# A decoder layer on one core: 128-column scores, a split step projection, a doubled context and new instruction orders

## The chip, the core and the metric

The kernel runs on one core of a Trainium2 chip. A core has five engines that work side by side and meet only at semaphores: TensorE (PE, with its weight loads as PEld), ScalarE (ACT), VectorE (DVE), GpSimd (POOL) and SyncE (SP), whose queue issues the DMAs here. The metric is the device time of one execution in microseconds (us), and the smaller the better.

## What is computed

The reference is one decoder layer over 128 sequences of 64 tokens with 128 features: a Mamba block, cross attention with 16 heads of 8 features, and a mixture of 8 experts of which each token takes 2, each followed by a residual and a layer norm. Cut to what matters:

```python
x_conv = silu(conv(x_in) + conv_b)
dt_lo, Bm, Cm = split(x_conv @ W_xp.T)
dt = softplus(dt_lo @ W_dt.T + b_dt)
h = exp(dt * A) * h + dt * Bm * x_conv          # a scan over the tokens, 16 states
y = ((h @ Cm) + x_conv * D) * silu(z)
x = layernorm(x + y @ W_out.T)
scores = (wq(x) heads) @ (wk(ctx) heads) / sqrt(8)   # 64 x 64 for each sequence and head
x = layernorm(x + softmax(scores) @ wv(ctx) @ Wo.T + bo)
out = layernorm(x + sum over 2 chosen experts of w_e * (gelu(x @ W1_e) @ W2_e + b2_e))
```

## The kernel before, in words

The tokens are cut into 16 chunks of 512 (`TOK`), which are 8 sequences or 4 tiles of 128 tokens. A chunk passes through six stages in six successive iterations (`START`): X (convolution), F (the projections of B, C and the step), S (the scan), A (attention), M (router and most experts), O (the last experts and the output). So one iteration works on up to six chunks, iterations -1 to 3 fill the pipeline, 4 to 13 are a loop of two iterations a pass, and 14 to 19 drain it. Each engine has its own `iteration`, an order written out by hand, in which calls for a stage without a chunk drop out. An engine takes its instructions in that order and waits at each for its semaphores, so a late one holds up everything behind it.

The names that matter:

- PSUM. `a_ps` is two banks for attention and convolution, handed on in the order `A_ORDER`, each user waiting (`wait_bank_read`) until the one before was read. `f_ps` is one bank for `xp`, `dt0`, `dt1`, `z0`, `z1` and the odd hidden units, in the order `F_ORDER`. `h_ps0` holds the even hidden units, `y_ps` the expert outputs, `b_ps` the broadcast of one state's B row, `in_ps` the scan input.
- Step (stage F). `x_proj` on PE (L563) makes 104 rows: B, C and the low-rank step. `low_copy` on ACT (L934) copies C and the step's rows into `att`, `split_b` on DVE (L1363, L1365) rounds B and keeps its rest, so that a one-pass `F32R` matmul of both parts loses nothing. `dt_proj` (L572) is a plain fp32 matmul for each of two halves; ACT takes Relu and Abs of it with the bias (`softplus_part`, L952), then Exp and Ln. `add_dt` (L1393) adds the two parts on DVE, `make_du` (L1397) multiplies by `xc`, each for two halves.
- Scan (stage S). For each of 16 states: a broadcast on PE (L580), `scan_input` on DVE (L1347), two decays on ACT (L834), the scan on DVE (L1354), a product and an add on POOL (L1544, L1553). C rows come by DMA into a ring of four, the scan's states lie in a ring of three.
- Attention (stage A). The output of the Mamba block is added to `xtok`, the residual loaded by DMA (`add_x1`, L1376). For tile t and half u, `scores` (L425) runs four matmuls of 64 columns by 256, two sequences s by two head groups g; the even sequence fills PSUM rows 0 to 63, the odd one 64 to 127. DVE takes the maximum and subtracts it (L1271, L1273), ACT takes Exp, PE transposes (L436), ACT copies, `values` (L451) multiplies, `normalise` (L1283, L1285) divides. `v_proj` (L489) projects each sequence of the context twice, into both PSUM halves. `k_part`, `q_part` and `v_part` on ACT mask heads.
- Experts. `hidden(u)` (L390 to L392) is three one-pass matmuls for one of 32 hidden units, `gelu(u)` (L843) on ACT, `project(e, t)` (L400) a quarter of an expert's second matmul, `combine(e)` (L1338) on DVE weighs and adds it.
- ACT reloads a function table (1.28 us) when it changes between Exp, Gelu, Silu and Ln. `skip_term` (L939) starts `ysum` with `xc * D`, on ACT.

Of the kernel before, what the change touches and what calls it, by code (L numbers as in the profile page):

```python
# [10 lines left out]
P = 128  # L11
# [15 lines left out]
for _name, _w in [("conv_w", HALVES * NCONV), ("conv_b", HALVES), ("b_dt", HALVES), ("skip_d", HALVES),  # L27
# [26 lines left out]
           "z0", "z1", "h17", "h19", "h21", "h23"]  # L54
ODD_AFTER_OTHER = [1, 9, 17]
# [6 lines left out]
NF = 3  # L62
LATE_HIDDEN = 24
STAGE = {n: "M" for n in OF_M} | {n: "X" for n in OF_X} | {n: "A" for n in OF_A}\
    | {"xp": "F", "dt0": "F", "dt1": "F", "z0": "S", "z1": "S"}\
# [3 lines left out]
def decoder_layer(nc, x_t, x_tok, ctx_t, params, w1, w2, out):  # L69
# [4 lines left out]
    with ctx:  # L74
# [15 lines left out]
        select_r = sb("select_r", [P, NSTATE], F32R)  # L90
        qscale = sb("qscale", [P, 8])
        kbias = sb("kbias", [P, 4])
        bo = sb("bo", [P, D])
# [17 lines left out]
        xtok = sb("xtok", [P, NT, D])  # L111
        ctxs = sb("ctxs", [P, TOK])
        x1 = sb("x1", [P, NT, D])
        x1t = sb("x1t", [P, TOK])
        qm = sb("qm", [P, 4, TOK // 2])
# [21 lines left out]
        comb_t, low, c_part = x1t[0:NEXP], att_cols[64:104], att_cols[80:96]  # L137
# [7 lines left out]
        b2_pad = pc("w_in", P, 2 * P)  # L145
        comb = pc("w_in", 0, 2 * NT * NEXP).rearrange("p (q t e) -> p q t e", q=2, t=NT)
# [12 lines left out]
        diag_done, spread_done, taps_done = sem("tap_diagonals"), sem("tap_rows_spread"), sem("taps_scaled")  # L159
        x_filled = sem("x_half_filled")  # L160
# [3 lines left out]
        low_done = sem("low_rows_copied")  # L164
        split_done = sem("b_split_step")
        sp_parts = sem("softplus_parts")
# [39 lines left out]
        def at(chunk, per, k):  # L206
# [12 lines left out]
                "xp": (split_done, 2, 2), "dt0": (sp_parts, 4, 2), "dt1": (sp_parts, 4, 4),  # L219
# [15 lines left out]

        spread_ps = [a_bank("x0"), a_ps[1 - bank("x0")]]
# [19 lines left out]
        def m_count(c, name):  # L256
            return at(c, len(OF_M), OF_M.index(name) + 1)

# [26 lines left out]
        SETUP_DVE = 18  # L285
# [5 lines left out]
        def _(sp):  # L291
            sp.dma_start(par[:], params).then_inc(par_in, 16)
            sp.dma_start(xt[:, 0, :], x_t[0]).then_inc(xt_in, 16)
            sp.dma_start(ctxs[:], ctx_t[0]).then_inc(ctx_in, 16)
            sp.dma_start(xtok[:], x_tok[0]).then_inc(xtok_in, 16)
# [12 lines left out]
            def load_xtok(A):  # L308
                if A + 1 < CHUNKS:
                    sp.wait_ge(x1_added, at(A, 1, 1))  # L310
                    sp.dma_start(xtok[:], x_tok[A + 1]).then_inc(xtok_in, 16)

            def load_ctx(A):
                if A + 1 < CHUNKS:
                    sp.wait_ge(a_filled, a_count(A, LAST_OF_CTX))
                    sp.dma_start(ctxs[:], ctx_t[A + 1]).then_inc(ctx_in, 16)
# [6 lines left out]
            def store_c(F, p):  # L323
                sp.wait_ge(low_done, at(F, 1, 1))
# [6 lines left out]
            def iteration(it, p):  # L331
# [7 lines left out]
                if A is not None:  # L339
                    load_xtok(A)  # L340
                if S is not None:
# [7 lines left out]
                    load_c(S, 1 - p, 13)  # L349
                    load_xt(S, it, p)  # L350
                    load_c(S, 1 - p, 14)
# [4 lines left out]
                if F is not None:  # L356
                    load_c(F, p, 0)
                    load_c(F, p, 1)
                    load_c(F, p, 2)
                if O is not None:  # L360
                    store_out(O, p)
                if F is not None:
                    load_c(F, p, 3)
            for it in range(min(START.values()), CHUNKS + max(START.values())):
# [5 lines left out]
        def _(pe):  # L370
# [3 lines left out]
            for h in range(HALVES):  # L374
# [3 lines left out]
            pe.matmul(f_ps[:, 0:D], pc("bv").to_broadcast([P, P]), pc("wo"), start=True, stop=False)  # L378
            pe.matmul(f_ps[:, 0:D], ones_row, pc("bo_row", rows=1), start=False, stop=True)\
                .then_inc(setup["pe"], 1)  # L380

# [31 lines left out]
            def scores(it, c, t, u):  # L413
# [1270 lines left out]
```

## Time and profile before

| what | us |
| --- | --- |
| median of 3 runs (1757.12 to 1758.22) | 1758.2 |
| the profiled execution | 1758.14 |
| its span on the core | 1756.4 |
| one iteration in the loop, in turn | 98.8, 100.7 |

The profile gives, for one execution, the busy time of each engine, windows of the span, the instructions in order of time with the idle time before them, groups of equal instructions with their mean, and the chain of work that ended last, followed back from the end. Times of a row are us from the start of the span. In a timeline a row "x16" merges 16 neighbours. A matmul's own duration holds its pipeline, so neighbours overlap, and the time from one start to the next is the better price; the chain has such times.

### The profile page before, as it was taken

To read this page: it belongs to the slowest core of one execution; us is meant where nothing else is said; L and a number is where in the kernel's file an instruction comes from. 1 tells how busy PE (TensorE), PEld (TensorE's weight loads), DVE (VectorE), ACT (ScalarE), POOL (GpSimd) and SP (SyncE) were. 2 spreads that over 40 slices of the span, in tenths; PEclk is the share of its full clock that TensorE was granted. 3 is DMA by queue.
4 is the path that set the end of the run, shared out by engine and by line. 5 is a ranking of instruction groups with operands and counts; after the bars stand their busy time and mean duration, and the time that the engine had idled before them with its cause. 6 is when DMAs were issued, how large, how long until landed. Compare 5 with 4: busy or idle time off the path is not lost.

```text
span 1756.4 us, 32093 instructions
## 1 busy us (share of the span) xinstructions
PE 1600.7 (91%) x11432; PEld 1206.0 (69%) x11432; DVE 1504.0 (86%) x2284; ACT 1510.0 (86%) x2313; POOL 1346.4 (77%) x743
## 2 busy tenths in 40 slices
PE   6467589999999999999999999999999998999997
PEld 2134367777777777777777777777777776777876
DVE  6899999999989898898989899898989999994321
ACT  5556589999999999999999999999999998987652
POOL 1999888797979789697978879796978978893000
PEclk9567899999999999999999999999999999999999
DMA  4212011121111111121211112111112111110000
GB/s 167 67 37 85 30 61 55 50 67 44 61 45 52 52 62 62 44 61 44 67 32 66 57 52 70 40 62 49 62 36 62 61 50 61 43 55 1 7 1 13
DMA packets 47194, 91.88 MB, mean 52 GB/s; under 512 B 5424, under 2 KB 5424, under 8 KB 46768
## 3 DMA queue, kind: packets, MB, share of 16 engines
q1 hardware_dynamic: 47024, 89.66, 15.6%
q8 instruction: 102, 1.67, 0.4%
q14 instruction: 68, 0.56, 0.1%
HBM read 84.92 MB, written 4.72 MB: 51 GB/s over the span
## 4 chain that ended last, share of the span: by engine, by line
ACT 33%; PE 31%; DVE 15%; issue 13%; POOL 7%; ACTq 0%; DVEq 0%; POOLq 0%
PE y_ps L400 10%; ACT hid L843 6%; ACT decay L834 5%; DVE state L1354 4%; ACT L834 4%; ACT L843 4%; DVE in_ps L1347 4%; POOL state L1544 4%; PE a_ps L425 3%; POOL ysum L1553 3%; DVE du L1397 3%; PE a_ps L549 3%; PE h_ps L390 3%; PE h_ps L392 2%; ACT x L849 2%
## 5 line engine op out<-in xcount | busy, mean ns | idle before, releaser
L1544 POOL TENSOR_TENSOR state<-state,c_all 128x1024 f32<-128x1024 f32 x256 | 629.4, 2464 | 172.1 <-DVE state L1354 170.0
L1553 POOL TENSOR_TENSOR ysum<-ysum,state 128x1024 f32<-128x1024 f32 x256 | 616.0, 2406 | 21.7 <-POOL state L1544 0.9
L1354 DVE TENSOR_TENSOR_SCAN state<-decay,in_ps 128x1024 f32<-128x1024 f32 x256 | 584.4, 2283 | 31.4 <-ACT decay L834 10.3
L400 PEld LDWEIGHTS y_ps<-w2s,hid 128*128 128x128 f32 x4096 | 492.1, 192 | 56.2 <-issue 33.2
L400 PE MATMUL y_ps<-w2s,hid 128*128 128x128 f32 x4096 | 514.4, 277 | 9.2 <-DVE acc L1338 8.1
L834 ACT ACTIVATE decay<-dt,par 128x504 f32<-128x504 f32 x512 | 336.3, 705 | 23.3 <-DVE state L1354 22.0
L1347 DVE TENSOR_TENSOR in_ps<-b_ps,du 128x1024 f32<-128x1024 f32 x256 | 313.4, 1224 | 33.4 <-PE b_ps L580 30.2
L843 ACT ACTIVATE hid<-h_ps,par 128x512 f32<-128x512 f32 x256 | 177.0, 691 | 80.0 <-PE h_ps L392 78.2
L580 PE MATMUL b_ps<-bc,select_r 128*128 128x512 f32 x256 | 145.2, 567 | 60.3 <-DVE in_ps L1347 53.2
L843 ACT ACTIVATE hid<-f_ps,par 128x512 f32<-128x512 f32 x256 | 177.2, 692 | 6.6 <-PE f_ps L392 5.8
L1338 DVE SCALAR_TENSOR_TENSOR acc<-y_ps,par,acc 128x128 f32<-128x128 f32 x448 | 124.6, 341 | 63.2 <-PE y_ps L400 63.2
L1533 POOL TENSOR_TENSOR ln_rs<-ln_mv,eps 128x4 f32<-128x4 f32 x48 | 9.8, 203 | 197.5 <-DVE ln_mv L1264 197.4
L843 ACT ACT_TABLE_LOAD x102 | 130.9, 1283 | 8.6 <-PE h_ps L392 6.8
L425 PE MATMUL a_ps<-km,qm 128*64 128x256 f32 x1024 | 131.1, 393 | 3.9 <-DVE probs L1273 2.0
L834 ACT ACT_TABLE_LOAD x102 | 130.9, 1283 | 1.8
L390 PE MATMUL h_ps<-x2t_hi,w_hi 128*128 128x512 f32 x256 | 121.9, 476 | 11.3 <-ACT hid L843 4.8
L549 PE MATMUL a_ps<-xt,w_tap 128*128 128x512 f32 (+3 forms) x256 | 126.5, 622 | 0.7 <-DMA xt<-x_t 0.6
L580 PEld LDWEIGHTS b_ps<-bc,select_r 128*128 128x128 f32 x256 | 51.1, 200 | 110.4 <-DVE in_ps L1347 70.9
L390 PE MATMUL f_ps<-x2t_hi,w_hi 128*128 128x512 f32 x256 | 108.4, 424 | 0.5 <-ACT hid L843 0.2
L425 PEld LDWEIGHTS a_ps<-km,qm 128*64 128x64 f32 x1024 | 67.7, 139 | 56.8 <-issue 15.4
L391 PE MATMUL f_ps<-x2t_hi,w_lo 128*128 128x512 f32 x256 | 101.8, 398 | 0.0
L391 PE MATMUL h_ps<-x2t_hi,w_lo 128*128 128x512 f32 x256 | 101.7, 397 | 0.0
(137 smaller groups left out, 2646.2 us busy)
## 6 DMA issues: line engine op xcount, KB each, us to landing
c_all<-c_rows SPq DMA_DIRECT2D x256, 256.0 KB, 3.2
xt<-x_t SPq DMA_DIRECT2D x16, 256.0 KB, 3.7
ctxs<-ctx_t SPq DMA_DIRECT2D x16, 256.0 KB, 4.2
xtok<-x_tok SPq DMA_DIRECT2D x16, 256.0 KB, 4.2
out<-acc SPq DMA_DIRECT2D x16, 256.0 KB, 3.4
hid<-w SPq DMA_DIRECT2D x1, 2048.0 KB, 9.7
w2s<-w SPq DMA_DIRECT2D x1, 2048.0 KB, 14.1
par<-params SPq DMA_DIRECT2D x1, 1005.5 KB, 4.8
```

Of the source, the lines that this page charges most:

```text
L390: pe.matmul(h_ps[u % 2][:], w_hi, x2t_hi[:], start=True, stop=False)
L391: pe.matmul(h_ps[u % 2][:], w_lo, x2t_hi[:], start=False, stop=False)
L400: mm = pe.matmul(y_ps[:, t * P:(t + 1) * P], hid[:, u % HID_RING, t * P:(t + 1) * P], w2s[:, u * D:(u + 1) * D], start=j == 0, stop=j == H ...
L425: mm = pe.matmul(a_bank(name)[s * SEQ:(s + 1) * SEQ, g * 256:(g + 1) * 256], q, k, start=True, stop=True)
L549: mm = pe.matmul(o, w_tap[:, h, k, :], x, start=sh == 0, stop=sh == NCONV - 1)
L580: pe.matmul(b_ps[:], select_r[:, n:n + 1].to_broadcast([P, P]), bc[:, q, :], start=True, stop=True).then_inc(b_ready, 1)
L834: act.activation(per_seq(decay[:, n % DECAY_RING, h, :])[:, :, 1:], per_seq(dt[:, q, h, :])[:, :, 1:], ACT.Exp, scale=neg_a[:, h * NSTATE ...
L843: act.activation(hid[:, u % HID_RING, :], h_ps[u % 2][:], ACT.Gelu_apprx_tanh, bias=pc("b1", u, u + 1)).then_inc(gelu_done, 1)
L1347: dve.tensor_tensor(in_ps[:], b_ps[:].unsqueeze(1).to_broadcast([P, HALVES, TOK]), du[:, q], ALU.mult)\
L1354: dve.tensor_tensor_scan(state_of(S, n).rearrange("p h t -> p (h t)"), decay[:, n % DECAY_RING].rearrange("p h t -> p (h t)"), in_ps[:].re ...
L1544: pool.tensor_tensor(h, h, c_all[:, n % C_RING, :].unsqueeze(1).to_broadcast([P, HALVES, TOK]), ALU.mult).then_inc(prod_done, 1)
L1553: pool.tensor_tensor(ysum[:, q], ysum[:, q], state_of(S, n), ALU.add).then_inc(add_done, 1)
```

## The change

1. *Scores over 128 columns.* `qm` puts the two head groups of one sequence side by side, so a matmul has 128 columns and fills all PSUM rows; two run in a call and not four. `scores(t, u)` now means sequence 2t+u, and `values` reads the transposed probabilities accordingly.
2. *Doubled context.* Two DMAs write each sequence of the context twice into `ctxs`, so that `v_proj` runs once for both PSUM halves. One row of 64 tokens is one piece of 256 bytes.
3. *Step projection in one split pass, run twice.* `split_b` rounds and splits the step's rows along with B; the weights (`w_dt_r`, with the bias in two rows) are built at the start by extra matmuls and small DVE instructions. `dt_proj` is one `F32R` matmul. It runs once for `softplus_abs` on ACT and again (`dr0`, `dr1`) for `add_dt` on DVE, which takes max(x, 0) out of PSUM and adds the Ln part. The Relu pass on ACT is gone. `low_copy` becomes `c_copy` with 32 rows.
4. *Residual loaded into x1.* `xtok` is gone, `x1` is loaded after the second residual add.
5. *One wide du.* `make_du` is one instruction of 1024 columns.
6. *Orders.* All hand-written orders are new, with orders of their own for iterations 0 and 1. Small tiles move into space of `par`, and the clearing of `decay` moves from DVE to POOL.

The core of the diff, cut:

```diff
-           "z0", "z1", "h17", "h19", "h21", "h23"]
-ODD_AFTER_OTHER = [1, 9, 17]
+           "z0", "z1", "h17", "h19", "dr0", "dr1", "h21", "h23"]
+ODD_AFTER_OTHER = [1, 9, 17, 21]
...
-            sp.dma_start(ctxs[:], ctx_t[0]).then_inc(ctx_in, 16)
-            sp.dma_start(xtok[:], x_tok[0]).then_inc(xtok_in, 16)
+            for r in range(2):
+                sp.dma_start(ctxs[:, :, r, :], ctx_t[0].rearrange("p (b t) -> p b t", b=NB)).then_inc(ctx_in, 16)
+            sp.dma_start(x1[:], x_tok[0]).then_inc(xtok_in, 16)
...
             def load_xtok(A):
...
-                    sp.wait_ge(x1_added, at(A, 1, 1))
-                    sp.dma_start(xtok[:], x_tok[A + 1]).then_inc(xtok_in, 16)
+                    sp.wait_ge(x2_added, at(A, 1, 1))
+                    sp.dma_start(x1[:], x_tok[A + 1]).then_inc(xtok_in, 16)
...
+            pe.wait_ge(spread_step, 8)
+            pe.matmul(f_ps[:, 0:E_IN], spread[:, 0], pc("w_dt_rows"), start=True, stop=False)
+            pe.matmul(f_ps[:, 0:P], spread[:, 1], ident, start=False, stop=False)
+            pe.matmul(f_ps[:, P:E_IN], spread[:, 2], ident, start=False, stop=True).then_inc(setup["pe"], 1)
...
                 for g in range(2):
-                    for s in range(2):
-                        q = qm[:, 2 * u + g, (t % 2) * P + s * SEQ:(t % 2) * P + (s + 1) * SEQ]
-                        k = km[:, :, t * P + s * SEQ:t * P + (s + 1) * SEQ]
-                        mm = pe.matmul(a_bank(name)[s * SEQ:(s + 1) * SEQ, g * 256:(g + 1) * 256],
-                                       q, k, start=True, stop=True)
+                    b = 2 * t + u
+                    mm = pe.matmul(a_bank(name)[:, g * 256:(g + 1) * 256],
+                                   qm[:, g, b % 4].rearrange("p g t -> p (g t)"), km[:, :, b * SEQ:(b + 1) * SEQ],
+                                   start=True, stop=True)
...
-                    for r in range(2):
-                        mm = pe.matmul(a_bank(name)[r * SEQ:(r + 1) * SEQ, k * P:(k + 1) * P],
-                                       ctxs[:, b * SEQ:(b + 1) * SEQ], pc("wv"), start=True, stop=True)
+                    mm = pe.matmul(a_bank(name)[:, k * P:(k + 1) * P], ctxs[:, b].rearrange("p r t -> p (r t)"),
+                                   pc("wv"), start=True, stop=True)
...
-            def dt_proj(it, F, h):
-                wait_bank_read(pe, it, f"dt{h}")
-                if h == 0:
-                    pe.wait_ge(low_done, at(F, 1, 1))
-                pe.matmul(f_ps[:], pc("w_dt_rows", h * P, (h + 1) * P),
-                          att_cols, start=True, stop=True).then_inc(f_filled, 1)
+            def dt_proj(it, F, q, h, again):
+                wait_bank_read(pe, it, f"dr{h}" if again else f"dt{h}")
+                if not again and h == 0:
+                    pe.wait_ge(split_done, at(F, 2, 2))
+                pe.matmul(f_ps[:], w_dt_r[:, h * P:(h + 1) * P], bc[:, q, :], start=True, stop=True).then_inc(f_filled, 1)
...
-                dve.tensor_copy(bc[0:48, p, :], f_ps[0:48, :]).then_inc(split_done, 1)
+                dve.tensor_copy(bc[0:104, p, :], f_ps[0:104, :]).then_inc(split_done, 1)
...
             def add_dt(F, p, h):
                 dve.wait_ge(sp_ln, at(F, 2, h + 1))
-                dve.tensor_tensor(dt[:, p, h, :], dt[:, p, h, :], du[:, p, h, :], ALU.add).then_inc(dt_done, 1)
+                dve.wait_ge(f_filled, f_count(F, f"dr{h}"))
+                dve.scalar_tensor_tensor(dt[:, p, h, :], f_ps[:], 0.0, du[:, p, h, :], ALU.max, ALU.add)\
+                    .then_inc(dt_done, 1)
...
-                dve.tensor_tensor(du[:, p, h, :], dt[:, p, h, :], xc[:, p, h, :], ALU.mult).then_inc(du_done, 1)
+                dve.tensor_tensor(du[:, p], dt[:, p], xc[:, p], ALU.mult).then_inc(du_done, 2)
```

Of the orders, the stretches of the loop that the steps below speak of (b is a broadcast, h a hidden unit, p a quarter of `project`, pt a transpose of probabilities, pv the values, x a conv tap, in a scan input):

```text
PE before   ... pt11, b10, h12, h13, h14, pv1, sc20, b2, sc21, sc30, h15, sc31, b11 ...
PE after    ... pt11, h12, h13, b10, h14, pv1, sc20, b2, sc21, sc30, b11, h15, sc31 ...
PE before   ... h18, b13, h19, x03, x02, x01, b14, p32, x00, pv3, p33, h20, h21, att, h22, h23, b15 ...
PE after    ... h18, b13, h19, pt31, x03, x02, b14, p32, x01, p33, x00, dr0, pv3, dr1, h20, h21, att, h22, h23, x13, b15 ...
DVE before  ... scan 12, add_dt 0, in 13, add_dt 1, scan 13, du, du, in 14, normalise 3, scan 14, combine 3, in 15 ...
DVE after   ... scan 12, in 13, scan 13, in 14, combine 3, add_dt 0, add_dt 1, normalise 3, scan 14, du, in 15 ...
ACT before  ... gelu 18, skip, x copy, gelu 19, 20, 21, skip, gelu 22, 23, decay 15, att copy, decays 0 to 2, silu ...
ACT after   ... gelu 18, 19, x copy, gelu 20, 21, att copy, gelu 22, 23, decay 15, decay 0, skip, skip, decays 0 to 2, silu ...
```

On ACT the table changes keep their number. On SP the loads of `x1` go to the end of an iteration and the store of the output ahead of C rows 1 to 3; on POOL the bias add `bias_x1` goes behind product 9.

## Rows read from the trace of the kernel before

**Rows 1.** Page, part 1: busy time, share and instructions of each engine

```profile
PE 1600.7 (91%) x11432; PEld 1206.0 (69%) x11432; DVE 1504.0 (86%) x2284; ACT 1510.0 (86%) x2313; POOL 1346.4 (77%) x743
```

**Rows 2.** Windows: stretch, its length, busy us (instructions) by engine, TensorE clock, DMA share, GB/s

```profile
36.00:126.00 90.00, 44.57 (x102) 19.97 (x101) 79.83 (x55) 51.06 (x78) 85.08 (x36) 0.60 0.16 50
...
381.00:479.80 98.80, 96.37 (x715) 74.05 (x714) 92.03 (x142) 94.65 (x146) 84.36 (x47) 1.00 0.17 55
479.80:580.50 100.70, 96.76 (x715) 74.15 (x714) 92.17 (x142) 95.13 (x146) 84.30 (x47) 1.00 0.16 54
```

**Rows 3.** Timeline of DVE, 376 to 480 us: start, us, engine, line, operation, [idle before]

```profile
376.62 1.23 DVE L1347 TENSOR_TENSOR in_ps<-b_ps,du 128x1024 f32<-128x1024 f32 x1 [0.49 <-PE b_ps L580]
...
381.04 3.43 DVE L1397 TENSOR_TENSOR du<-dt,xc 128x512 f32<-128x512 f32 x2
...
409.30 0.19 DVE L1295 COPY probs_t<-a_ps 128x32 f32<-128x32 f32 x1 [1.86 <-PE a_ps L512]
```

**Rows 4.** Timeline of ACT, 384 to 484 us

```profile
385.85 0.71 ACT L939 ACTIVATE ysum<-xc,par 128x512 f32<-128x512 f32 x1
...
388.30 0.69 ACT L843 ACTIVATE hid<-f_ps,par 128x512 f32<-128x512 f32 x1
...
390.92 0.58 ACT L898 ACTIVATE x1t<-a_ps 128x512 f32<-128x512 f32 x1
391.40 3.74 ACT L834 ACTIVATE decay<-dt,par 128x504 f32<-128x504 f32 x6
...
402.06 0.69 ACT L843 ACTIVATE hid<-h_ps,par 128x512 f32<-128x512 f32 x1
...
454.64 0.69 ACT L843 ACTIVATE hid<-h_ps,par 128x512 f32<-128x512 f32 x1 [0.35 <-PE h_ps L392]
```

**Rows 5.** Timeline of PE, 384 to 484 us

```profile
386.24 0.63 PE L527 MATMUL a_ps<-par,att 128*128 128x128 f32 x4 [1.01 <-DVE att L1285]
...
451.67 0.50 PE L580 MATMUL b_ps<-bc,select_r 128*128 128x512 f32 x1 [0.48 <-DVE in_ps L1347]
```

**Rows 6.** Groups by line and form: count, busy us, mean ns, idle before

```profile
L1544 POOL TENSOR_TENSOR state<-state,c_all 128x1024 f32<-128x1024 f32 x256 | 629.4, 2464 | 172.1 <-DVE state L1354 170.0
...
L425 PE MATMUL a_ps<-km,qm 128*64 128x256 f32 x1024 | 131.1, 393 | 3.9 <-DVE probs L1273 2.0 <-issue 1.6
...
L1397 DVE TENSOR_TENSOR du<-dt,xc 128x512 f32<-128x512 f32 x32 | 52.7, 1687 | 0.0
...
L1393 DVE TENSOR_TENSOR dt<-dt,du 128x512 f32<-128x512 f32 x32 | 39.1, 1224 | 8.6 <-ACT du L961 8.6
...
L1371 DVE TENSOR_TENSOR ysum<-ysum,gz 128x1024 f32<-128x1024 f32 x16 | 22.9, 1434 | 3.0 <-POOL ysum L1553 3.0
...
L952 ACT ACTIVATE dt<-f_ps,par 128x512 f32<-128x512 f32 x32 | 21.4, 670 | 9.6 <-PE f_ps L572 9.5
...
L1376 DVE TENSOR_TENSOR x<-a_ps,xtok 128x512 f32<-128x512 f32 x16 | 10.7, 669 | 1.9 <-PE a_ps L463 1.9
```

**Rows 7.** Chain that ended last, 381 to 480.5 us: start, us, what

```profile
387.56 0.23 PE f_ps L390
...
431.26 1.88 PE a_ps L425 x16
433.14 0.42 PE b_ps L580
433.56 0.89 PE y_ps L400 x8
434.45 0.86 PE f_ps L572 x2
```

**Rows 8.** Page, part 6: DMA issues, size, median us to landing

```profile
ctxs<-ctx_t SPq DMA_DIRECT2D x16, 256.0 KB, 4.2
```

**Rows 9.** Timeline of PE, 9 to 14 us

```profile
10.90 0.64 PE L378 MATMUL f_ps<-par 128*128 128x128 f32 x2
```

**Rows 10.** Timeline of POOL, 39 to 200 us

```profile
191.37 2.37 POOL L1544 TENSOR_TENSOR state<-state,c_all 128x1024 f32<-128x1024 f32 x1 [1.75 <-DVE state L1354]
```

More of the change, by code:

```diff
@@ L257, in m_count, with f_count @@
             return at(c, len(OF_M), OF_M.index(name) + 1)
+        def f_count(c, name):
+            return at(c, NF, ("xp", "dt0", "dt1", "dr0", "dr1").index(name) + 1)
         def y_count(c, name):
@@ L468, in k_proj @@
             def k_proj(it, A):
-                pe.wait_ge(ctx_in, at(A, 16, 16))
+                pe.wait_ge(ctx_in, at(A, 32, 32))
                 wait_bank_read(pe, it, "k")
-                pe.matmul(a_bank("k")[:], pc("wk"), ctxs[:], start=True, stop=True).then_inc(a_filled, 1)
+                pe.matmul(a_bank("k")[:], pc("wk"), ctxs[:, :, 0, :], start=True, stop=True).then_inc(a_filled, 1)
             def q_proj(it, c, half):
@@ L1063, in iteration @@
                         gelu(M, 3)
+                        gelu(M, 4)
                     if A is not None:
@@ L1113, in iteration @@
                         ln_scale(O, 2, acc[:, p], 1)
-                    if M is not None:
-                        gelu(M, 10)
                     if A is not None:
@@ L1118, in iteration @@
                     if M is not None:
+                        gelu(M, 10)
                         gelu(M, 11)
@@ L1401, in iteration @@
                 F, S, A, M, O = (c.get(x) for x in "FSAMO")
-                if S is not None:
-                    scan_input(S, 1 - p, 0)
-                    scan(S, 0)
-                    scan_input(S, 1 - p, 1)
-                if O is not None:
-                    combine(O, p, 5)
-                if S is not None:
-                    scan(S, 1)
-                if A is not None:
-                    gate(A, p)
-                if S is not None:
-                    scan_input(S, 1 - p, 2)
@@ L1429, in iteration @@
-                if F is not None:
-                    split_b(F, p)
-                if S is not None:
-                    scan(S, 4)
-                if O is not None:
-                    combine(O, p, 7)
-                if M is not None:
-                    weigh_experts(M, 1 - p)
-                if O is not None:
-                    ln_stats(O, 2, acc[:, p], acc_done, y_count(O, "e7"))
-                if S is not None:
-                    scan_input(S, 1 - p, 5)
-                    scan(S, 5)
@@ L1472, in iteration @@
-                if A is not None:
-                    shift(A, 2, 1)
-                    shift(A, 3, 0)
-                if S is not None:
-                    scan(S, 10)
-                if A is not None:
-                    shift(A, 3, 1)
-                if S is not None:
-                    scan_input(S, 1 - p, 11)
-                    scan(S, 11)
-                if M is not None:
-                    combine(M, 1 - p, 2)
-                if A is not None:
-                    normalise(A, 2, F)
@@ L1486, in iteration @@
-                if S is not None:
-                    scan_input(S, 1 - p, 12)
-                    scan(S, 12)
-                if F is not None:
-                    add_dt(F, p, 0)
-                if S is not None:
-                    scan_input(S, 1 - p, 13)
-                if F is not None:
-                    add_dt(F, p, 1)
-                if S is not None:
-                    scan(S, 13)
-                if F is not None:
-                    make_du(F, p, 0)
-                    make_du(F, p, 1)
@@ L1596, in iteration @@
                     add(S, 1 - p, 7)
+                    add(S, 1 - p, 8)
+                    product(S, 9)
                 if A is not None:
@@ L1599, in iteration @@
                 if S is not None:
-                    add(S, 1 - p, 8)
-                    product(S, 9)
                     add(S, 1 - p, 9)
```

1028 lines of the change are left out of this document (655 added, 373 removed).

## The prediction

> **What bounds the kernel now.** I read the page's shares first [rows 1]: TensorE (PE) 91%, ScalarE (ACT) and VectorE (DVE) 86%, GpSimd (POOL) 77%. Such averages decide nothing, because the run is a pipeline that fills and drains. So I cut it into stretches [rows 2]. While the first chunk is scanned (36 to 126 us), POOL is busy 85.1 of 90 us: it multiplies and adds the scan's states, and nothing else is near its limit. In the full loop one iteration takes 98.8 or 100.7 us in turn; PE is busy 96.4, ACT 94.7 and DVE 92.0 of the 98.8. Three engines lie within 7% of the period, so taking work off one of them shortens the loop only if the hand-overs follow.
>
> Then I followed one period through the timelines. From the first gelu of an iteration (402.06 [rows 4]) ACT sets the pace of PE up to the router's logits, for which DVE waits 1.86 us [rows 3]. From there DVE works almost without a gap to the softplus sum `add_dt` and to `make_du`, 3.43 us for its two halves [rows 3]. Behind them stands `normalise` of the last tile, for which PE waits 1.01 us [rows 5]. PE then feeds gelus 22 and 23, and from the end of gelu 23 (388.30 + 0.69 = 388.99) ACT works in one piece of 13.07 us to the next 402.06 [rows 4]. That circle is what the change has to shorten.
>
> **The change, part by part** (per chunk; iterations 3 to 15, 13 of them, carry nearly the full load).
>
> *Scores over 128 columns.* 1024 score instructions with 131.1 us of busy time [rows 6] become 512. That looks like a half and is not: 512 columns of fp32 are two instructions in 0.86 us, so 256 columns cost 0.215 an instruction, and sixteen in a row would take 3.44; they took 1.88 [rows 7]. The two 64-wide halves already run side by side. Afterwards eight instructions take 8 x 0.215 = 1.72: 0.16 less for each of four pairs of calls, 0.65 a chunk. The broadcast right behind such a group took 0.42, where a one-pass matmul of its size takes 0.23 [rows 7]; the other 0.19 I leave out of the sum. The Trainium skill (TensorEngine Tiling (Array Packing), "Key Properties") says that a change of tiling mode drains the engine. By that rule the 0.19 is the drain and goes with it; with four groups PE's saving below would be 2.5 and not 1.7.
>
> *Value projection, doubled context.* Pairs of 64-wide matmuls become single ones; by the same reckoning they save 0 to 0.3, and I take 0.2. The context is loaded twice, in pieces of 256 bytes. It lands in 4.2 us today [rows 8]; it is issued late in an iteration and read some 25 us later, so I cost it at nothing, and that gap is its cover. Only state 15's C row is queued behind it, and POOL has three products and three adds of about 2.4 [rows 6] ahead of that row. Were the cover gone, it would be a POOL stall of the load's own 4 us or more.
>
> *Step projection.* Two fp32 projections of 0.86 become four one-pass matmuls of 0.23 [rows 7]: 1.72 - 0.92 = 0.8 less. PE together: 0.65 + 0.2 + 0.8, about 1.7. ACT loses two Relu passes of 0.67 [rows 6], 1.34. The cast in `split_b` takes 104 partitions and not 48, at the same 512 columns; an add over all 128 partitions takes 0.67 [rows 6], so it can't grow. The projection waits for that split as it did, since both use `f_ps`. `add_dt` reads PSUM and one SBUF operand; today it reads two from SBUF and takes 1.22 in the mean, where the residual add of that size out of PSUM takes 0.67 [rows 6]: 1.1 less on DVE. The price is a hand-over: `dr0`, `add_dt` 0, `dr1`, `add_dt` 1 and hidden unit 21 use the bank `f_ps` in turn. Behind `add_dt` on DVE stand `normalise` 3 (PE's attention transpose waits for it) and scan 14 (POOL); behind `dr1` on PE stands hidden unit 20 (ACT).
>
> *One wide du.* Two halves cost 2 x 1.69; the gating multiply has the wide size and operands and costs 1.43 in the mean [rows 6]. Bounds: 1.43, or with a POOL product of 2.4 to wait for, 3.8. I take 1.43, since `make_du` now follows a scan as the gate does: 1.9 less. The Trainium skill (SBUF — State Buffer, "Who interferes with whom") lets a VectorE instruction with two SBUF inputs and a GpSimd one that reads SBUF exclude each other. By that rule the slow end stays possible for du and its saving would turn into 0.4 lost, while `add_dt` is out of the contest.
>
> *Residual loaded into x1.* On SP its DMA moves from behind state 5's row to the end of the iteration and waits for the second residual add. Behind it stands the store of the C rows, due some 20 us later; the first residual add also comes only after the router. Cost nothing. The store of the output moves ahead of three row loads, its own wait over by then. POOL's bias add moves behind product 9, and nothing needs it before the second residual add.
>
> *Orders.* Three moves matter. (1) Broadcast 10 stood ahead of hidden unit 12 on PE and waited 0.48 for DVE [rows 5]; it now stands behind unit 13. Unit 12 then starts 1.5 earlier, of which 0.5 is DVE's, whose score reductions stop waiting for PE. ACT waited for these units (0.35 ahead of gelu 14 [rows 4]) and works without a gap from there to gelu 16, which lets unit 18 and broadcast 13 go on PE. So broadcast 13, for which DVE waits 0.49 [rows 3], comes about 1.5 earlier. (2) `normalise` 3 now precedes `make_du`. Stepping PE, DVE and ACT through the new order from there, with 0.86 for a conv tap (two instructions of 512 columns) and 0.89 for a quarter of a projection [rows 7]: `combine` 3 waits for the last quarter, `add_dt` 1 waits about 0.6 for `dr1`, unit 21 about 0.3 for `add_dt` 1, and gelu 23 ends 1.4 earlier than now. (3) The two skip terms, 0.71 each [rows 4], stood between gelus, in time in which ACT waited for PE. They move behind gelu 23, into ACT's gapless piece; the attention copy of 0.58 leaves it [rows 4]. Neighbours overlap by 0.1 (the copy starts at 390.92, the next at 391.40), so the piece grows by 2 x 0.61 - 0.48, about 0.75.
>
> **Sum.** Loop: -1.4 + 0.75 = -0.65 an iteration, x 13 = -8.5. Start: six more fp32 instructions stand on PE ahead of the first conv tap; two there took 0.64 [rows 9], so about 2, up to 4 with the time between them, and 0.7 for DVE's longer set-up; the first chunk's step, alone on its engines, loses two Relus and gets 1.2 back from them: +1.5. Iteration 1 stays POOL's: -0.3. In iteration 2 POOL waited 1.75 for scan 14, which stood behind du [rows 10]: -2. Drain, one chunk's attention: -1. Together -10.3. The profiled execution took 1758.14 (span 1756.4 and 1.74 around it) and the median is 1758.2: so about 1748.
>
> **Rivals.**
> - *The relief passes through whole*: if PE's total and not the circle is the bound, each iteration loses 1.7: 13 x 1.7 + 2 = 24, 1734. For it: PE busy 96.4 of 98.8. Against: part of that is matmuls that stand waiting, and the circle crosses all engines.
> - *Eaten at the boundary*: gelu 23 comes only some 0.75 earlier, which goes back into ACT's longer piece; the loop is unchanged, 1757. This is also the case where the scores and the step hardly do what the change says.
> - *Slower, the shared bank*: if gelu 16 is no earlier, DVE gets to `combine` 3 no sooner than now, and the hand-over on `f_ps` stands whole ahead of the attention transpose. Stepped so, gelu 23 is 0.4 later, and with the 0.75 it is +1.15 an iteration: 13 x 1.15 - 2 = +13, 1771. It decides when less than about 0.85 of advance reaches broadcast 13. For it: PE has no gap from unit 18 on, so `dr0` can't come early. Against: DVE's 3 us less.
>
> **Chances.** Forecast 0.43 (1739 to 1754), whole relief 0.20, unchanged 0.15, slower 0.22. A measurement of this kernel can tell about 0.2% (3.5 us) from no change. Faster 0.63, same 0.15, slower 0.22. The range runs from 1729, below the second case by the open start and drain, to 1768, which leaves out the worse half of the last one.
>
> **What would show it.** A pair of score calls at 1.72 (right) or near 0.95 (then the halves had not run together). `add_dt` near 0.7, none long; `make_du` near 1.4. ACT's piece from gelu 23 to the next first gelu near 13.8. A wait of some 0.6 between the two `add_dt`, and none of POOL for scan 14 in iteration 2. Periods near 98.1 and 100. The forecast is wrong if the period is over 99, with PE or DVE idle at `f_ps` by over 1 us, or if a context or C row is late.

## The result and the profile after

| | before | after |
| --- | --- | --- |
| median, us | 1757.7 (6 runs, 1753.8 to 1758.7) | 1749.6 (6 runs, 1749.0 to 1751.2) |
| profiled execution, its span | 1758.14, 1756.4 | 1750.06, 1748.3 |
| start to the router's copy `x2t` of iteration 3 | 202.45 | 198.42 |
| iteration 3 (copy to copy) | 101.89 | 102.38 |
| iterations 4 to 15, mean | 99.71 | 99.22 |
| from the copy of iteration 16 to the end | 255.5 | 256.9 |

The ratio is 0.996, with a 95% interval from 0.9949 to 0.9971: faster by 0.4%. The forecast was 1748. The span is 8.1 shorter: 4.0 of it before iteration 3, 5.4 in iterations 3 to 15, and 1.4 given back in the drain. The forecast had -0.8, -8.5 and -1. So a sum with three wrong parts came out near the right time: the start brought 3.2 more than forecast and the loop 3.1 less, and that these two made up for each other was luck.

Page, part 1, after, and the windows for the same stretches as [rows 2] (length, busy us by engine, TensorE clock, DMA share, GB/s):

```profile
PE 1578.0 (90%) x10670; PEld 1246.3 (71%) x10670; DVE 1457.7 (83%) x2282; ACT 1497.6 (86%) x2284; POOL 1343.2 (77%) x744
```

```profile
36.00:126.00 90.00, 39.52 (x84) 19.56 (x84) 75.16 (x53) 52.77 (x78) 85.56 (x38) 0.60 0.18 50
300.80:399.20 98.40, 95.13 (x668) 76.22 (x667) 88.86 (x141) 93.77 (x145) 83.89 (x47) 1.00 0.18 57
399.20:499.70 100.50, 95.37 (x664) 76.79 (x663) 88.64 (x141) 94.06 (x144) 84.96 (x47) 0.98 0.19 57
```

PE lost 22.7 us of busy time and DVE 46.3 against [rows 1]; the span lost 8.1. The rival "the relief passes through whole" (1734) is refuted by these lines.

Groups by line and form, after (count, busy us, mean ns, idle before), the answer to [rows 6]:

```profile
L437 PE MATMUL a_ps<-km,qm 128*128 128x256 f32 x512 | 134.5, 396 | 8.8 <-DVE probs L1456 6.9 <-issue 1.6
...
L1577 DVE SCALAR_TENSOR_TENSOR dt<-f_ps,du 128x512 f32<-128x512 f32 x32 | 22.1, 691 | 20.7 <-PE f_ps L587 15.2 <-ACT du L1059 5.6
L1582 DVE TENSOR_TENSOR du<-dt,xc 128x1024 f32<-128x1024 f32 x16 | 21.5, 1346 | 0.1
```

Half as many score instructions have the same busy time (134.5 for 131.1): the halves had indeed run side by side. In the records of the trace before, two such halves start 0.007 us apart (431.189 and 431.196). `add_dt` takes 0.69 and `make_du` 1.35 in the mean. The new idle time stands ahead of `add_dt`: 15.2 us of waiting for PE.

Timeline of DVE after, around `add_dt`, and of ACT, the answers to [rows 3] and [rows 4]:

```profile
371.73 1.23 DVE L1530 TENSOR_TENSOR in_ps<-b_ps,du 128x1024 f32<-128x1024 f32 x1 [1.47 <-PE b_ps L594]
...
377.40 1.13 DVE L1521 SCALAR_TENSOR_TENSOR acc<-y_ps,par,acc 128x128 f32<-128x128 f32 x4 [0.76 <-PE y_ps L414]
...
379.94 0.69 DVE L1577 SCALAR_TENSOR_TENSOR dt<-f_ps,du 128x512 f32<-128x512 f32 x1 [0.78 <-PE f_ps L587]
...
383.23 1.20 DVE L1582 TENSOR_TENSOR du<-dt,xc 128x1024 f32<-128x1024 f32 x1
```

```profile
380.56 0.69 ACT L943 ACTIVATE hid<-h_ps,par 128x512 f32<-128x512 f32 x1 [1.72 <-PE h_ps L406]
...
383.52 0.69 ACT L943 ACTIVATE hid<-f_ps,par 128x512 f32<-128x512 f32 x1
...
386.74 1.32 ACT L1040 ACTIVATE ysum<-xc,par 128x512 f32<-128x512 f32 x2
...
398.02 0.69 ACT L943 ACTIVATE hid<-h_ps,par 128x512 f32<-128x512 f32 x1
```

DVE, which worked almost without a gap here before (0.49 ahead of scan input 13 [rows 3]), now stands waiting for PE for 3.0 us in three places. ACT's piece from the end of gelu 23 (383.52 + 0.69 = 384.21) to the first gelu at 398.02 is 13.81 long, with both skip terms in it; the forecast was 13.8. ACT waits 0.64 ahead of the x copy, where the first skip term used to stand, and 1.72 for unit 20 behind that copy.

### The profile page after: what moved, and what is told of

Same layout as the page of the kernel before. It is cut to its first block, busy times and chain, and to the rows that moved or that the text cites. A ratio compares the mean times of both kernels' runs of the same rounds, so it can differ in the third digit from the quotient of the medians.

```text
span 1748.3 us, 30594 instructions
## 1 busy us (share of the span) xinstructions
PE 1578.0 (90%) x10670; PEld 1246.3 (71%) x10670; DVE 1457.7 (83%) x2282; ACT 1497.6 (86%) x2284; POOL 1343.2 (77%) x744
## 2 busy tenths in 40 slices
DMA packets 78164, 95.96 MB, mean 55 GB/s; under 512 B 38449, under 2 KB 38449, under 8 KB 77745
## 4 chain that ended last, share of the span: by engine, by line
ACT 35%; PE 28%; DVE 15%; issue 13%; POOL 8%; ACTq 0%; DVEq 0%; POOLq 0%
PE y_ps L414 7%; ACT decay L934 7%; ACT hid L943 7%; DVE state L1537 5%; POOL state L1778 4%; ACT L943 4%; ACT L934 4%; PE a_ps L562 3%; DVE in_ps L1530 3%; POOL ysum L1787 3%; PE h_ps L404 2%; DVE par L1454 2%; PE f_ps L404 2%; ACT x L949 2%; PE f_ps L406 2%
## 5 line engine op out<-in xcount | busy, mean ns | idle before, releaser
L1787 POOL TENSOR_TENSOR ysum<-ysum,state 128x1024 f32<-128x1024 f32 x256 | 608.4, 2377 | 22.7 <-POOL state L1778 0.4
L1767 POOL TENSOR_TENSOR ln_rs<-par,eps 128x4 f32<-128x4 f32 x48 | 9.7, 202 | 194.3 <-DVE par L1447 194.3
L437 PE MATMUL a_ps<-km,qm 128*128 128x256 f32 x512 | 134.5, 396 | 8.8 <-DVE probs L1456 6.9
L404 PE MATMUL h_ps<-x2t_hi,w_hi 128*128 128x512 f32 x256 | 120.5, 471 | 15.2 <-ACT hid L943 10.1
L404 PE MATMUL f_ps<-x2t_hi,w_hi 128*128 128x512 f32 x256 | 116.1, 454 | 3.3 <-DVE dt L1577 2.0
L437 PEld LDWEIGHTS a_ps<-km,qm 128*128 128x128 f32 x512 | 94.4, 195 | 32.1 <-DVE probs L1456 10.7
L406 PE MATMUL f_ps<-x2t_lo,w_hi 128*128 128x512 f32 x256 | 101.9, 398 | 0.0
```

The source lines that it names most:

```text
L404: pe.matmul(h_ps[u % 2][:], w_hi, x2t_hi[:], start=True, stop=False)
L406: pe.matmul(h_ps[u % 2][:], w_hi, x2t_lo[:], start=False, stop=True).then_inc(h_ready, 1)
L437: mm = pe.matmul(a_bank(name)[:, g * 256:(g + 1) * 256], qm[:, g, b % 4].rearrange("p g t -> p (g t)"), km[:, :, b * SEQ:(b + 1) * SEQ], s ...
L1787: pool.tensor_tensor(ysum[:, q], ysum[:, q], state_of(S, n), ALU.add).then_inc(add_done, 1)
```

## The experiments

Each is an edit of the changed kernel. "Period" is the mean of iterations 4 to 15 of its profiled execution, as in the table above (99.22 after); the shorter iterations of the loop, whose clock is 1.00, are given beside it where that matters (98.38 after). Ratios are to the kernel before, from runs on the same chip; the changed kernel's own is 0.996. In the expectations, theory 1 is the prediction's circle of hand-overs, and theory 2 is that the total work of an engine, TensorE's above all, sets the period.

**e1: the skip terms back between the gelus.**

```diff
                         step_decay(F, p, 0, 0)
-                        skip_term(F, A, p, 0)
-                        skip_term(F, A, p, 1)
...
                         gelu(M, 19)
+                    if F is not None:
+                        skip_term(F, A, p, 0)
                     if X is not None:
                         x_copy(X, 1 - p, 0)
+                    if F is not None:
+                        skip_term(F, A, p, 1)
```

> The changed kernel with one move undone: on ScalarE the two skip terms stand between gelu 19 and gelu 20 again, not in the piece after gelu 23. Theory 1, the circle through gelu 23 and ScalarE's gapless piece sets the period: the piece from the end of gelu 23 to the next first gelu falls from 13.8 to about 12.6 us, each of 13 iterations loses 0.9 to 1.2, and the time is 1734 to 1738. Theory 2, TensorE's total sets the period (it works without a gap from unit 18 on and waits only 0.28 for gelu 24): the piece shortens, but the period loses at most 0.3, and the time is 1746 to 1750.

Measured: 1739.4 us, ratio 0.9898 (0.9883 to 0.9913); period 98.42, the shorter iteration 97.32. Timeline of ACT:

```profile
375.96 0.72 ACT L1040 ACTIVATE ysum<-xc,par 128x512 f32<-128x512 f32 x1
...
377.31 0.71 ACT L1040 ACTIVATE ysum<-xc,par 128x512 f32<-128x512 f32 x1
379.13 0.69 ACT L943 ACTIVATE hid<-h_ps,par 128x512 f32<-128x512 f32 x1 [1.10 <-PE h_ps L406]
...
382.10 0.69 ACT L943 ACTIVATE hid<-f_ps,par 128x512 f32<-128x512 f32 x1
...
395.48 0.69 ACT L943 ACTIVATE hid<-h_ps,par 128x512 f32<-128x512 f32 x1
```

The piece is 12.69 long, 1.12 shorter, and the time from the first gelu to gelu 23 stays as it was. The period follows by 0.80 in the mean and 1.06 in the shorter iterations. The time lies a little over the range of theory 1 (1734 to 1738) and far below that of theory 2. Not one instruction was removed: a place in the circle is worth 10 us. This kernel is faster than both the one before and the changed one.

**e2: broadcast 10 ahead of hidden unit 12 again.**

```diff
                         probs_transposed(it, A, 1, 1)
+                    if S is not None:
+                        broadcast_b(S, 1 - p, 10)
                     if M is not None:
                         hidden(it, M, 12)
                         hidden(it, M, 13)
-                    if S is not None:
-                        broadcast_b(S, 1 - p, 10)
```

> The changed kernel with one move undone: on TensorE the broadcast of state 10 stands ahead of hidden unit 12 again. Theory 1 (circle): it waits for VectorE, units 12 to 14 and with them gelu 16, unit 18 and broadcast 13 come 0.6 to 1.0 later, and the period with them: 1757 to 1763. Theory 2 (totals): no work is added, 1749 to 1751.

Measured: 1766.0 us, ratio 1.005 (1.0036 to 1.0064); period 100.36. Timeline of PE:

```profile
349.92 0.50 PE L594 MATMUL b_ps<-bc,select_r 128*128 128x512 f32 x1 [0.48 <-DVE in_ps L1529]
```

This is the wait of [rows 5] again, of the same 0.48. The period grows by 1.14 in the mean and by 1.0 in the shorter iterations (99.38), the upper end of the expectation, and the time is over its range. Without this one move the change would have been slower than the kernel before.

**e5: `make_du` ahead of `normalise` 3 and scan 14.**

```diff
                         add_dt(F, p, 1)
+                        make_du(F, p)
                     if A is not None:
                         normalise(A, 3, F)
                     if S is not None:
                         scan(S, 14)
-                    if F is not None:
-                        make_du(F, p)
```

> The changed kernel with make_du moved ahead of normalise 3 and scan 14 on VectorE. Theory 1 (circle): the attention transpose comes 1.2 to 1.4 later (longer if du has to wait for GpSimd there), gelus 22 and 23 with it, and the period grows by 1.0 to 1.4: 1762 to 1768. Theory 2 (totals): VectorE's work is the same, 1749 to 1752.

Measured: 1776.6 us, ratio 1.0109 (1.0093 to 1.0124); period 101.36. Timelines of DVE and PE, and a window of PE's clock:

```profile
382.68 2.14 DVE L1582 TENSOR_TENSOR du<-dt,xc 128x1024 f32<-128x1024 f32 x1
```

```profile
385.45 0.63 PE L540 MATMUL a_ps<-par,att 128*128 128x128 f32 x4 [1.86 <-DVE att L1468]
```

```profile
385.00:390.00 5.00, 4.55 (x13) 3.07 (x14) 2.48 (x2) 2.86 (x4) 2.35 (x1) 0.66 0.02 3
```

In this place du meets a POOL add (it ends at 383.72) and takes 2.14 and not 1.20; the attention transpose waits 1.86. The shorter iterations, at a clock of 1.00, take 100.3, 1.9 more; in others the clock falls to 1.2 GHz for a while behind that wait, and they take up to 104.0. The expectation for the circle (1762 to 1768) was too low: it had 1.0 to 1.4 an iteration and no price for the clock. The order of `normalise` 3 and du, one line of the change, is worth 27 us.

**e4: `make_du` in two halves, in its new place.**

```diff
-                dve.tensor_tensor(du[:, p], dt[:, p], xc[:, p], ALU.mult).then_inc(du_done, 2)
+                for h in range(HALVES):
+                    dve.tensor_tensor(du[:, p, h, :], dt[:, p, h, :], xc[:, p, h, :], ALU.mult).then_inc(du_done, 1)
```

> The changed kernel with make_du as two instructions of 512 columns in the same place. If the place behind scan 14 is what made du short, the halves take about 0.67 each and not the 1.69 of before, and the time is 1749 to 1752. If the width is what did it, they take 1.4 to 1.7 each: 2 us more on VectorE behind normalise 3, off the circle by theory 1 (at most +0.5 an iteration, up to 1757), in the bound by a theory that VectorE's total counts (+2 an iteration, 1775).

Measured: 1758.6 us, ratio 1.0007 (0.9998 to 1.0016); period 99.63, the shorter iteration 98.41. Timelines of DVE and of POOL:

```profile
388.80 0.67 DVE L1583 TENSOR_TENSOR du<-dt,xc 128x512 f32<-128x512 f32 x1
...
389.38 2.85 DVE L1583 TENSOR_TENSOR du<-dt,xc 128x512 f32<-128x512 f32 x1
```

```profile
197.60 2.35 POOL L1779 TENSOR_TENSOR state<-state,c_all 128x1024 f32<-128x1024 f32 x1 [1.48 <-DVE state L1537]
...
389.03 2.66 POOL L1779 TENSOR_TENSOR state<-state,c_all 128x1024 f32<-128x1024 f32 x1 [1.60 <-DVE state L1537]
```

It is the width, not the place: the two halves take 3.5 together where one wide instruction takes 1.20 in the same place, though not 1.4 to 1.7 each, as expected. The first half takes 0.67; a POOL product gets going at 389.03, and the second half ends 0.5 behind the product's end (391.69). The wide du of the changed kernel starts ahead of that product and the product is the one that waits (3.19 against 2.36). The Trainium skill (SBUF — State Buffer, "Who interferes with whom") has these two kinds of instruction exclude each other; the trace agrees. In the shorter iterations of the loop the 2.2 us do not count: 98.41 against 98.38. They count at the start, where POOL now waits 1.49 for scan 2 and 1.48 for scan 15 of the second chunk, and for neither in the changed kernel: from the first conv tap to iteration 3's copy it is 189.4 against 185.3. The loop's mean is longer by 0.41 all the same, some 5 us in all, in the longer iterations (up to 101.49, with a clock of 0.98); whether the halves bring that on isn't shown. The time is a little over the 1757 that the expectation allowed.

**e3: scores in 64-wide halves, in the new layout.**

```diff
-                    mm = pe.matmul(a_bank(name)[:, g * 256:(g + 1) * 256],
-                                   qm[:, g, b % 4].rearrange("p g t -> p (g t)"), km[:, :, b * SEQ:(b + 1) * SEQ],
+                    for s in range(2):
+                        mm = pe.matmul(a_bank(name)[s * SEQ:(s + 1) * SEQ, g * 256:(g + 1) * 256],
+                                       qm[:, g, b % 4, s, :], km[:, :, b * SEQ:(b + 1) * SEQ],
```

> The changed kernel with each score call as four matmuls of 64 columns again, in the new layout of qm. By the sum's reckoning (halves side by side) a pair of calls takes 1.88 and not 1.76, and the b_ps broadcast behind a group 0.19 more. Theory 1 (circle): the scores stand ahead of gelu 16's piece, where TensorE still waits 0.5 for ScalarE, so little passes on: +0.1 to +0.3 an iteration, 1750 to 1754. Theory 2 (TensorE's total): +0.65 an iteration or +1.4 with the broadcasts, 1758 to 1768. If halves do not run together: 3.4 a pair, +6 an iteration.

Measured: 1751.4 us, ratio 0.9964 (0.995 to 0.9978); period 99.22. Timeline of PE at a pair of calls, after and e3:

```profile
328.80 0.39 PE L406 MATMUL f_ps<-x2t_lo,w_hi 128*128 128x512 f32 x1
329.03 1.89 PE L437 MATMUL a_ps<-km,qm 128*128 128x256 f32 x8
330.57 0.58 PE L594 MATMUL b_ps<-bc,select_r 128*128 128x512 f32 x1
330.99 0.38 PE L414 MATMUL y_ps<-w2s,hid 128*128 128x128 f32 x2
```

```profile
328.98 0.39 PE L406 MATMUL f_ps<-x2t_lo,w_hi 128*128 128x512 f32 x1
329.30 1.95 PE L438 MATMUL a_ps<-km,qm 128*64 128x256 f32 x16
331.18 0.50 PE L595 MATMUL b_ps<-bc,select_r 128*128 128x512 f32 x1
331.51 0.38 PE L414 MATMUL y_ps<-w2s,hid 128*128 128x128 f32 x2
```

From the matmul ahead to the projection behind it is 2.19 against 2.53, so PE has 0.34 more to do at this pair, and there are four pairs in an iteration. The mean period doesn't move; the shorter iterations grow by 0.22, from 98.38 to 98.60, as theory 1 has it (+0.1 to +0.3). The rest goes into time in which PE waited: in iteration 4 its waits add up to 1.76 and not 2.74. In the time of a run the headline of the change is worth nothing that these runs can tell.

**e7: the context once, the value projection in 64-wide pairs.**

```diff
-                    mm = pe.matmul(a_bank(name)[:, k * P:(k + 1) * P], ctxs[:, b].rearrange("p r t -> p (r t)"),
-                                   pc("wv"), start=True, stop=True)
+                    for r in range(2):
+                        mm = pe.matmul(a_bank(name)[r * SEQ:(r + 1) * SEQ, k * P:(k + 1) * P],
+                                       ctx1[:, b * SEQ:(b + 1) * SEQ], pc("wv"), start=True, stop=True)
```

> The changed kernel with the context loaded once and in one piece a row, and the value projection as pairs of 64-wide matmuls again. If the doubled load is hidden and the projection off the circle, as the forecast took it: 1748 to 1752, and the load lands in about 4.2 us again where the two take 5.2. If the many small pieces delay C rows or the projection counts, the time moves by 3 us or more: below 1746 if the load cost something, above 1753 if the projection brought something.

Measured: 1759.0 us, ratio 1.0004 (0.9993 to 1.0015); period 99.85. Page, part 6, after and e7, then the timeline of PE at one quarter of the projection, after and e7:

```profile
ctxs<-ctx_t SPq DMA_DIRECT2D x32, 256.0 KB, 5.2
```

```profile
ctxs<-ctx_t SPq DMA_DIRECT2D x16, 256.0 KB, 4.2
```

```profile
309.71 0.61 PE L502 MATMUL a_ps<-par,ctxs 128*128 128x128 f32 x4
310.16 1.05 PE L477 MATMUL a_ps<-par,ysum 128*128 128x128 f32 x8
```

```profile
310.48 0.66 PE L501 MATMUL a_ps<-par,ctxs 128*64 128x128 f32 x8
311.07 1.16 PE L475 MATMUL a_ps<-par,ysum 128*128 128x128 f32 x8
```

Start to start the pairs take 0.59 and the single ones 0.45, and with the gap of some 0.1 ahead of the pairs it is 0.23 to 0.25 a quarter, in four places of an iteration. Busy time shows little of it (44.2 against 42.2 us). The Trainium skill (TensorEngine Tiling (Array Packing), "Key Properties") says that changing the tiling mode drains the engine; gaps on either side of the 64-wide group are what that would look like. Two of the quarters stand on PE between the first gelu and the router's logits, in the circle. The shorter iterations grow by 0.44 (98.82), about what two quarters take, and the mean period by 0.63. The edit takes back the doubled load too, so it does not price the load alone. The doubled load lands 1.0 later, but no engine is seen to wait for it: behind the set-up the only wait for a DMA is PE's 3.0 for `xt` in iteration 1, which e7 has too (2.99).

**e8: the hand-over of `f_ps` taken apart.**

```diff
-           "z0", "z1", "h17", "h19", "dr0", "dr1", "h21", "h23"]
-ODD_AFTER_OTHER = [1, 9, 17, 21]
+           "z0", "z1", "h17", "dr0", "h19", "dr1", "h21", "h23"]
+ODD_AFTER_OTHER = [1, 9, 17, 19, 21]
...
                         scan_input(S, 1 - p, 13)
+                    if F is not None:
+                        add_dt(F, p, 0)
```

(On PE `dr0` stands behind broadcast 13, unit 19 behind broadcast 14, `dr1` where `dr0` was.)

> The changed kernel with the hand-over of f_ps taken apart: the order is h17, dr0, h19, dr1, h21. On TensorE dr0 stands right behind broadcast 13 and unit 19 behind broadcast 14; on VectorE add_dt 0 stands behind scan input 13. VectorE's wait of 0.78 between the two add_dt and unit 21's wait of 0.16 should go. If the hand-over is in the circle, normalise 3 comes 1.4 earlier and gelu 23 by about 1: 1735 to 1740. If TensorE, which works there without a gap, hides it, only the 0.16 to 0.4 counts: 1744 to 1749.

Measured: 1742.4 us, ratio 0.9908 (0.9893 to 0.9923); period 98.57, the shorter iteration 98.02. DVE's 0.78 and unit 21's 0.16 are gone. The shorter iterations gain 0.36, as expected of a hand-over that PE hides; the rest comes from iterations in which the clock fell after and not here, above all iteration 15 (99.12 against 95.85). So the time lies between the two ranges of the expectation.

**e9: e1 and e8 together.**

> Both edits: the skip terms between gelu 19 and gelu 20 (1739.4 alone) and the hand-over taken apart. If they add up: 1725 to 1737, by how much the hand-over alone brings. If TensorE is by now the bound (2.5 us idle of an iteration of 97.3 with the skip terms moved): 1737 to 1741.

Measured: 1736.7 us, ratio 0.9877 (0.9862 to 0.9892); period 98.28. They don't add up: 7 us of e8 have become 3, and the interval overlaps that of e1. In one iteration PE now waits some 2.3 us in all.

**e10 and e11: e9 with broadcast 13 ahead of unit 18.** In e10 the order on `f_ps` was h17, dr0, dr1, h19, which the expectation does not say.

```diff
+                    if S is not None:
+                        broadcast_b(S, 1 - p, 13)
                     if M is not None:
                         hidden(it, M, 18)
-                    if S is not None:
-                        broadcast_b(S, 1 - p, 13)
```

> The kernel with both edits (skip terms moved, hand-over taken apart; 1736.7), and broadcast 13 ahead of hidden unit 18 on TensorE, in the 0.53 us in which TensorE waits for gelu 16. VectorE's wait of 1.49 for that broadcast should fall below 0.3 and TensorE have 0.2 less to do behind the wait. If VectorE's arrival still counts in the circle: 0.5 to 1.0 less an iteration, 1723 to 1731. If TensorE, by now without a gap behind unit 18, sets the period: 0.2 less, 1733 to 1737.

> The kernel with the skip terms moved and the order h17, dr0, h19, dr1, h21 on f_ps (1736.7 us), and broadcast 13 ahead of hidden unit 18 on TensorE. The kernel that ran as e10 had the order h17, dr0, dr1, h19 instead, by a slip: unit 19 waited 1.11 for add_dt 1 there and broadcast 14, for which VectorE waited 1.71, stood behind it. Here unit 19 needs only add_dt 0. If VectorE's arrival still counts: 0.5 to 1.0 less an iteration, 1723 to 1731. If TensorE, by now without a gap behind unit 18, sets the period: 0.2 less, 1733 to 1737.

Measured: e10 1750.5 us, ratio 0.9949 (0.9933 to 0.9964); e11 1737.8 us, ratio 0.9879 (0.9852 to 0.9907). In e10 PE waited 1.11 at unit 19 and the gain of e9 was lost; the time is far over both ranges of its expectation. e11 is no faster than e9, and lies just over the second case of its expectation (1733 to 1737). Timeline of DVE in e11:

```profile
370.77 1.23 DVE L1532 TENSOR_TENSOR in_ps<-b_ps,du 128x1024 f32<-128x1024 f32 x1
...
378.41 1.13 DVE L1523 SCALAR_TENSOR_TENSOR acc<-y_ps,par,acc 128x128 f32<-128x128 f32 x4 [2.02 <-PE y_ps L414]
```

DVE's wait for broadcast 13 is gone and stands whole in front of `combine` 3. Hurrying DVE brings nothing any more here: PE works without a gap from unit 18 to unit 23, which makes PE the likely bound of e9 in this stretch.

**e6: the general order on PE in iteration 0.**

```diff
-                if isinstance(it, int) and it == 0:
+                if False:
```

> The changed kernel with TensorE's own order for iteration 0 replaced by the general one: the two dt projections follow the x projection without conv taps between them, and dr0 stands behind four taps. If what shortened the first chunk's step is that TensorE was kept at work and at its full granted clock (before: 0.53 from 27 to 33 us, after: 1.00), the clock falls there again, the first make_du starts 1 to 2 us later than 32.95, and the total is 1750 to 1752. If the two Relu passes and the fp32 projections are all of it, make_du starts at 32.6 to 33.3 and the total is unchanged.

Measured: 1751.9 us, ratio 0.997 (0.9957 to 0.9983); first `make_du` at 35.43 against 32.95. Windows of the first step, before, after and e6:

```profile
20.00:27.00 7.00, 2.76 (x6) 1.06 (x6) 1.37 (x2) 4.42 (x7) 0.00 (x0) 0.92 0.23 77
27.00:33.00 6.00, 6.00 (x8) 2.24 (x7) 0.49 (x1) 4.43 (x7) 0.00 (x0) 0.53 0.25 91
```

```profile
20.00:27.00 7.00, 6.13 (x15) 2.41 (x14) 2.66 (x3) 4.71 (x7) 0.00 (x0) 1.00 0.08 21
27.00:33.00 6.00, 4.05 (x11) 1.92 (x11) 1.44 (x3) 5.47 (x8) 0.00 (x0) 1.00 0.47 156
```

```profile
20.00:27.00 7.00, 3.31 (x8) 1.20 (x7) 2.54 (x3) 4.71 (x7) 0.00 (x0) 0.87 0.11 35
27.00:33.00 6.00, 6.00 (x9) 2.28 (x8) 0.00 (x0) 5.35 (x7) 0.00 (x0) 0.58 0.44 140
```

The own order puts conv taps between the parts of the step; PE works on (6.13 us busy up to 27) and stays at 2.4 GHz. With the general order it stands waiting (3.31 us busy), runs mostly at 1.2 GHz from 27 to 33, as before the change, and the step ends 2.5 us later. That is kept to iteration 3 (2.56). The edit changes two things at once, the clock and the place of `dr0` behind four taps that run at the lower clock, and their shares are not told apart. From the C copy to `make_du` e6 takes 12.75, more than the 11.92 before, although its two Relu passes are gone as well.

## Why the forecast was near, and where its steps failed

- *What bounds the kernel.* The circle held. e1, e2 and e5 move work without adding any and shift the period by -0.80, +1.14 and +2.14; e3 adds 0.34 to a pair of calls on PE and shifts the mean by nothing and the shorter iterations by 0.22. One reading was too simple: while the first chunk is scanned, DVE is busy 79.83 of 90 us [rows 2], so it is near its limit too.
- *Loop, -0.65 forecast, -0.49 measured in iterations 4 to 15; -5.4 and not -8.5 in all.* The terms: ACT's piece +0.75, measured 13.07 to 13.81. Gelu 23 1.4 earlier, measured 85.80 to 84.57 from the first gelu to the end of gelu 23, 1.23. That is the term that was mis-sized: broadcast 13 came 1.35 and not 1.5 earlier; PE and DVE then lost 0.1 up to gelu 23, as forecast. The first gelus, from the timelines of ACT before and after:

```profile
303.19 0.69 ACT L843 ACTIVATE hid<-h_ps,par 128x512 f32<-128x512 f32 x1
```

```profile
299.64 0.69 ACT L943 ACTIVATE hid<-h_ps,par 128x512 f32<-128x512 f32 x1
```

In iteration 3 there was no gain at all (+0.49); its granted clock was 0.93 after and 0.95 before, and what brought that on stays open. Of the prediction's own sign of being wrong, a period over 99 came true in the mean (99.22), and an idle time at `f_ps` of over 1 us did not.
- *The shared bank, 0.6 and 0.3 forecast, 0.78 and 0.16 measured.* The rival "slower" did not decide, since 1.35 of advance reached broadcast 13, more than its 0.85. e2 shows how near it was.
- *Value projection, "0 to 0.3, and I take 0.2".* Mis-sized: e7 gives 0.44 in the shorter iterations and 0.63 in the mean. I reckoned matmuls and no gaps around a group. It stood in PE's total alone, and is in the circle.
- *Scores.* A pair 1.72 forecast; 0.88 a call in the chain after, 1.76. With what stands around it the pair saves 0.34 (e3), as much as the 0.16 of the sum and the 0.19 that I left out of it together. Even so it is worth nothing in time that e3 can tell.
- *Wide du, 1.43.* It takes 1.20 in the loop. The bound of 3.8 was the right one to fear: 2.54 and 2.19 in iterations 1 and 2. The saving was put on DVE's path in the loop; e4 shows 4.1 of it at the start, and none in the shorter iterations.
- *Start, +1.5 forecast before iteration 1.* The wrong sign: POOL's first product came 1.04 earlier. Two terms failed. "Loses two Relus and gets 1.2 back" measured 2.1, from 11.92 to 9.81 between the C copy and `make_du`, and not for the reason given: e6, without the Relus but with the general order, takes 12.75. What brought it is TensorE's own order for iteration 0 and the clock that goes with it, for which the sum has no term; I did not look at the clock of that stretch, 0.53. The set-up was put at 2.7, and the first conv tap came 0.96 later: the six instructions take 0.98 from start to start, where I had multiplied durations that overlap. But over the runs above, with the same set-up, the tap starts anywhere from 12.8 to 14.5, so that part isn't settled.
- *Iteration 2, -2 forecast, -2.9 measured; iteration 1 none, -0.3 forecast.* POOL's wait for scan 14 [rows 10] is gone, for the reason given.
- *Drain, -1 forecast, +1.4 measured.* Iteration 17 took 81.46 before and 81.53 after, though PE's busy time in it fell from 79.86 to 78.72: the attention's saving is off the path there. What was overlooked is iteration 15, which has no taps; it counts to the loop, but what happens in it reaches into iteration 16. Timeline of PE after, and windows of iterations 15 and 16, after and e6:

```profile
1469.05 0.79 PE L587 MATMUL f_ps<-bc,w_dt_r 128*128 128x512 f32 x1 [2.27 <-ACT hid L943]
```

```profile
1392.27:1491.39 99.12, 92.00 (x652) 75.70 (x651) 88.02 (x141) 91.50 (x141) 82.48 (x46) 0.97 0.18 54
1491.39:1584.80 93.41, 87.34 (x641) 72.94 (x640) 82.23 (x133) 81.93 (x124) 80.88 (x46) 0.98 0.16 46
```

```profile
1396.22:1492.73 96.51, 89.22 (x652) 73.29 (x651) 87.93 (x141) 91.34 (x140) 82.48 (x46) 1.00 0.18 56
1492.73:1585.42 92.69, 86.50 (x641) 71.31 (x640) 82.12 (x133) 81.81 (x124) 80.86 (x46) 1.00 0.17 47
```

`dr0` has to wait for gelu 19, since the bank is handed on from unit 19, and without taps PE stands for 2.27. Behind that the clock fell in the one execution (2.6 and 0.7 us more in the two iterations) and not in the other. So 0.7 of the drain's 1.4 hang on it, and 0.2 of the loop's mean: with e6's iteration 15 that would be 99.00. What is left of the 1.4, some 0.7, stays open.

## What to carry to other kernels

Draw the circle of hand-overs first, and ask of each moved instruction whether it enters a piece in which its engine has no gap: two short copies in the wrong place cost more here than the headline edit brought. Price a step with the clock of its own stretch, above all in the fill and the drain, and look there for engines that lose their filler work. A group of narrow matmuls can cost more than its busy time, by the gaps on both sides of it: here 0.23 to 0.34 us a group. And check a near total term by term: here two misses of some 3 us made up for each other.

## What the hardware showed that was not expected

- Moving conv taps between the parts of the first step kept TensorE at its upper level (1.00 from 20 to 33 us); without them it was granted 0.53 (before) and 0.58 (e6) from 27 to 33 us. In e6 the step ended 2.5 us later, by the clock and the order together.
- The same wait of 2.3 us in the same place was followed by a fall of the clock in one execution and by none in another.
- One wide two-input instruction of DVE held up POOL's product (3.19 for 2.36) and took 1.20; cut into two halves, the first took 0.67, the product started, and the second half was held up by it (2.85).
- Two score matmuls of 64 columns, for the two halves of the PSUM rows, started 0.007 us apart and ran side by side.
- The doubled context raised the DMA packets under 512 bytes from 5424 to 38449, and its landing from 4.2 to 5.2 us, without a wait of an engine for it.
